# Attention scores in two 64-row halves of the PE array, with the causal mask as a matmul of its own

### What is the reference?

```python
rows = jnp.arange(Tx)
allowed = (rows[:, None] % 3 != 0) | (rows[None, :] <= rows[:, None])
for i in range(L):
    h = layernorm(x, ln1_g[i], ln1_b[i])
    q = (h @ wq[i] + bq[i]).reshape(Bx, Tx, H, hd).transpose(0, 2, 1, 3)
    k = (h @ wk[i] + bk[i]).reshape(Bx, Tx, H, hd).transpose(0, 2, 1, 3)
    v = (h @ wv[i] + bv[i]).reshape(Bx, Tx, H, hd).transpose(0, 2, 1, 3)
    att = jnp.einsum('bhqd,bhkd->bhqk', q, k) * scale
    att = jnp.where(allowed[None, None], att, neg_inf)
    att = jax.nn.softmax(att, axis=-1)
    y = jnp.einsum('bhqk,bhkd->bhqd', att, v)
    ...
```

### What was edited?

A head's stack now takes 64 rows instead of 128 (48 rows of products, one of a mask, three of the maximum): even heads lie in rows 0 to 63, odd heads in rows 64 to 127, two heads to a slot. A score tile is one matmul of 256 columns; the current item's head j is interleaved with the next item's head j^1, which lies in the other half. The causal steps are added by one matmul for both diagonal blocks. The second 128 tokens of each sequence are kept turned by one, so that both diagonal blocks have the same steps; loads of x and stores of the result are split for it. The reads of one group of stacks go from six DMAs to sixteen, those of the maxima from one to two.

```diff
-ROW_MASK = 0
 N_MASK = 43
-ROW_PROD = 64
-ROW_ALL = 112
-ROW_MAX = 113
-ROWS = 116
+ROW_ALL = 48
+ROW_MAX = 49
+ROWS = 52
+SLOTS = H // 2
+TURNED = [(slice(0, 112), slice(1, 113)), (slice(112, 127), slice(113, 128)), (slice(127, 128), slice(0, 1))]
...
+    mask = np.zeros((P, 3 * P), np.float32)
+    for r in range(2):
+        qrows[64 * r + ROW_ALL] = masked
+        krows[64 * r + ROW_ALL] = np.where(q >= P - 1, BIG, 0.0)
+        krows[64 * r + ROW_MAX:64 * r + ROW_MAX + 3] = 1.0
+        for j in range(N_MASK):
+            mask[64 * r + j, 0:P] = np.where((q[0:P] > 3 * j) & (q[0:P] < P - 1), BIG, 0.0)
+            mask[64 * r + j, P + 3 * j] = 1.0
+            mask[64 * r + j, 2 * P + j] = 1.0
...
-            for n, m, a in ((0, 3, 0), (3, 2, 1), (5, 1, 2)):
-                rows = slice(ROW_PROD + 8 * n, ROW_PROD + 8 * (n + m))
-                q = d[a, 0:1][:, :, hs, :].rearrange("n d h t -> n d (h t)")
-                sp.dma_start(qst[item.p][rows, hs, :], q.to_broadcast([m, HD, 8 * T])).then_inc(sem(f"stack_in{g}"), 16)
-                k = d[0:m, 1][:, :, hs, :].rearrange("n d h t -> n d (h t)")
-                sp.dma_start(kst[item.p][rows, hs, :], k).then_inc(sem(f"stack_in{g}"), 16)
+            ss = slice(4 * g, 4 * g + 4)
+            for r in range(2):
+                q = [d[a:a + 1, 0, r, :, ss, :].rearrange("a d s t -> a d (s t)") for a in range(3)]
+                k = [d[a:a + 1, 1, r, :, ss, :].rearrange("a d s t -> a d (s t)") for a in range(3)]
+                k01 = d[0:2, 1, r, :, ss, :].rearrange("a d s t -> a d (s t)")
+                base = 64 * r
+                for n in range(2):
+                    rows = slice(base + 16 * n, base + 16 * n + 16)
+                    sp.dma_start(qst[item.p][rows, ss, :], q[n].to_broadcast([2, HD, 4 * T])).then_inc(sem(f"stack_in{g}"), 16)
+                    sp.dma_start(kst[item.p][rows, ss, :], k01).then_inc(sem(f"stack_in{g}"), 16)
+                for n in range(2):
+                    rows = slice(base + 32 + 8 * n, base + 40 + 8 * n)
+                    sp.dma_start(qst[item.p][rows, ss, :], q[2 * n]).then_inc(sem(f"stack_in{g}"), 16)
+                    sp.dma_start(kst[item.p][rows, ss, :], k[2 - 2 * n]).then_inc(sem(f"stack_in{g}"), 16)
...
-            sp.dma_start(qst[item.p][ROW_MAX:ROW_MAX + 3, 8 * g:8 * g + 8, :],
-                         nm_rows[:, g, :]).then_inc(sem(f"max_in{g}"), 16)
+            for r in range(2):
+                sp.dma_start(qst[item.p][64 * r + ROW_MAX:64 * r + ROW_MAX + 3, 4 * g:4 * g + 4, :],
+                             nm_rows[64 * r:64 * r + 24, g, :]).then_inc(sem(f"max_in{g}"), 16)
...
+        def corners(bank):
+            return bank[:, :, :].rearrange("p a b -> p (a b)").rearrange("p (n c) -> p n c", c=P)[:, 0:4:3, :]
+
+        def score_tile(bank, item, h, a, transposed):
+            base = 64 * (h % 2)
+            rows = slice(base, base + (ROWS if transposed else ROW_MAX))
+            x, y = (kst, qst) if transposed else (qst, kst)
+            pe.matmul(bank[:, a, :], x[item.p][rows, h // 2, a * P:(a + 1) * P], y[item.p][rows, h // 2, :],
+                      start=(a == 0), stop=False, skip_group_check=True)
+
+        def score_mask(bank, h, transposed):
+            rows = slice(64 * (h % 2), 64 * (h % 2) + N_MASK)
+            if transposed:
+                return pe.matmul(corners(bank)[:, :, 0:P - 1:3], maskb[rows, 0, :],
+                                 maskb[rows, 2:3, 0:N_MASK].to_broadcast([N_MASK, 2, N_MASK]),
+                                 start=False, stop=True, skip_group_check=True)
+            return pe.matmul(corners(bank), maskb[rows, 1, :], maskb[rows, 0:1, :].to_broadcast([N_MASK, 2, P]),
+                             start=False, stop=True, skip_group_check=True)
...
-                    scores(st_ps[j % 2], k, j, True, True, True)
-                if w.next is not None and j <= 10:
-                    row_scores(w.next, j)
+                    score_tile(st_ps[j % 2], k, j, 0, True)
+                if w.next is not None:
+                    n = w.next
...
+                    score_tile(sm_ps[h % 2], n, h, 0, False)
                 if w.cur is not None:
-                    scores(st_ps[j % 2], w.cur, j, True, False, True).then_inc(sem("st_mm"), 1)
-                if w.next is not None and j in (10, 11, 12):
-                    for h in {10: (11, 12, 13), 11: (14,), 12: (15,)}[j]:
-                        row_scores(w.next, h)
+                    score_tile(st_ps[j % 2], w.cur, j, 1, True)
+                if w.next is not None:
+                    score_tile(sm_ps[h % 2], w.next, h, 1, False)
+                if w.cur is not None:
+                    score_mask(st_ps[j % 2], j, True).then_inc(sem("st_mm"), 1)
+                if w.next is not None:
+                    score_mask(sm_ps[h % 2], h, False).then_inc(sem("sm_mm"), 1)
```

More of the change, by code:

```diff
@@ L54, in constants @@
     q = np.arange(T)
+    masked = (q % 3 == 0) & (q < P)
     qrows = np.zeros((P, T), np.float32)
     krows = np.zeros((P, T), np.float32)
[L57 to L62, removed]
+    mask = np.zeros((P, 3 * P), np.float32)
[7 more added lines that the diff above has]
+            mask[64 * r + j, 2 * P + j] = 1.0
     ident = np.eye(P, dtype=np.float32)
-    tri = np.triu(np.ones((P, P), np.float32))
+    tri = np.zeros((P, 2 * P), np.float32)
+    for t in range(2):
+        at = (np.arange(P) + t) % P
+        tri[:, t * P:(t + 1) * P] = at[:, None] <= at[None, :]
     rev = np.tile(E - np.arange(E, dtype=np.float32), (P, 1))
@@ L69, in constants @@
     dump = DUMP + np.arange(NT, dtype=np.float32)[None, :] * P + np.arange(P, dtype=np.float32)[:, None]
-    return {"qrows": qrows, "krows": krows, "ident": ident, "tri": tri, "rev": rev, "dump": dump, "perm": perm}
+    return {"qrows": qrows, "krows": krows, "ident": ident, "tri": tri, "rev": rev, "dump": dump, "perm": perm,
+            "mask": mask}
 class Item:
@@ L153, in hold @@
                 eng.tensor_tensor(to, scratch[:, 0:1], scratch[:, 0:1], ALU.add)
-    parts_d = [nc.dram_tensor(f"parts_d{p}", (3, 2, HD, H, T), BF16, kind="Internal").ap() for p in range(2)]
+    parts_d = [nc.dram_tensor(f"parts_d{p}", (3, 2, 2, HD, SLOTS, T), BF16, kind="Internal").ap() for p in range(2)]
     xbuf_d = nc.dram_tensor("xbuf_d", (DUMP + NB * T, P), F32, kind="Internal").ap()
@@ L162, in _build @@
     XR = sb("x_inner", [P, NT * P])
-    qst = [sb(f"q_stack{p}", [P, H, T], BF16) for p in range(2)]
-    kst = [sb(f"k_stack{p}", [P, H, T], BF16) for p in range(2)]
+    q_stack = sb("q_stack", [P, 2, SLOTS, T], BF16)
+    k_stack = sb("k_stack", [P, 2, SLOTS, T], BF16)
+    qst = [q_stack[:, p] for p in range(2)]
+    kst = [k_stack[:, p] for p in range(2)]
+    maskb = sb("maskb", [P, 3, P], BF16)
+    experts = [sb(f"expert_rows{q}", [HALF, 16, P]) for q in range(2)]
     vpad = [sb(f"v_pad{p}", [P, 2, H, 32]) for p in range(2)]
@@ L171, in _build @@
     parts = sb("parts", [P, 3, 2 * T], BF16)
-    maxes = [sb(f"maxes{p}", [P, H, 2]) for p in range(2)]
+    maxes = [sb(f"maxes{p}", [P, 2, 2, 8]) for p in range(2)]
     nm_rest = sb("nm_rest", [P, 2, 16])
-    nm_parts = sb("nm_parts", [P, 2, 8, 16], BF16)
-    nm_rows = sb("nm_rows", [48, 2, P], BF16)
+    nm_parts = sb("nm_parts", [P, 2, 2, 8, 8], BF16)
+    nm_rows = sb("nm_rows", [P, 2, P], BF16)
     yraw = sb("yraw", [P, 2 * T])
@@ L190, in _build @@
     identb = sb("identb", [P, P], BF16)
-    trib = sb("trib", [P, P], BF16)
+    trib = sb("trib", [P, 2, P], BF16)
     onesb = sb("onesb", [P, P], BF16)
@@ L265, in run_steps @@
             step(Step(s), None)
-    N_LOADS = len(consts) + L * (6 + 2 + 1 + 4) + 5 + 3
+    N_LOADS = len(consts) + L * (6 + 4 + 1 + 4) + 5 + 3
     def xt_tile(n):
@@ L275, in expert_rows @@
     def expert_rows(q):
-        buf = (qst[0], qst[1], kst[0], kst[1])[q]
-        return buf[0:HALF, :, :].rearrange("p h t -> p (h t)").bitcast(F32).rearrange("p (n c) -> p n c", c=P)
+        if q >= 2:
+            return experts[q - 2][:, :, :]
+        buf = (q_stack, k_stack)[q]
+        return buf[0:HALF, :, :, :].rearrange("p i h t -> p (i h t)").bitcast(F32).rearrange("p (n c) -> p n c", c=P)
     def sync_tail(sp):
@@ L288, in sync_tail @@
             sp.dma_start(rows, yout[:, e % 4, :, :]).then_inc(sem(f"y_stored{e % 4}"), 16)
-        ov = out.rearrange("b (t p) c -> p (b t) c", p=P)
+        ov = out.rearrange("b (t p) c -> p b t c", p=P)
+        rows = XO[:, :].rearrange("p (b t c) -> p b t c", t=2, c=P)
         for g in range(NT // 4):
             sp.wait_ge(sem("result"), g + 1)
-            sp.dma_start(ov[:, 4 * g:4 * g + 4, :], XO[:, g * 4 * P:(g + 1) * 4 * P].rearrange("p (n c) -> p n c", c=P)
-                         ).then_inc(sem("stored"), 16)
-        sp.wait_ge(sem("stored"), 16 * (NT // 4))
+            bs = slice(2 * g, 2 * g + 2)
+            sp.dma_start(ov[:, bs, 0, :], rows[:, bs, 0, :]).then_inc(sem("stored"), 16)
```

(89 more changed lines are left out.)

9 lines of the change are left out of this document (7 added, 2 removed).

### What did one profiled run look like?

How to read it: one execution, slowest core, us unless ns; L and a number is a source line. 1 busy time by engine, 2 the same in 40 slices (tenths; PEclk the granted TensorE clock), 3 DMA queues, 4 the chain that set the end, 5 groups by cost and what they waited for, 6 DMA issues and landing times.

```text
span 1133.1 us, 24178 instructions
## 1 busy us (share of the span) xinstructions
PE 895.9 (79%) x8107; PEld 604.7 (53%) x8108; DVE 649.5 (57%) x1896; ACT 592.9 (52%) x1147; POOL 494.5 (44%) x837
## 2 busy tenths in 40 slices
PE   0169998988999999999998999999999986206900
PEld 0134565655666666666665666666666655205800
DVE  0355655455676667667766776666666522802435
ACT  0314565556666666666666666666766653002313
POOL 2222323122454555455454555454453358470064
PEclk9997788789998899889999998998988988557955
DMA  3221133233111111111111111111111000016224
GB/s 99 70 84 45 45 125 111 81 100 104 52 49 47 43 43 43 45 54 43 46 51 45 46 50 44 44 44 44 58 45 51 24 1 1 14 53 127 59 60 97
DMA packets 67907, 64.76 MB, mean 57 GB/s; under 512 B 11265, under 2 KB 55297, under 8 KB 67841
## 3 DMA queue, kind: packets, MB, share of 16 engines
q1 hardware_dynamic: 65792, 59.71, 18.3%
q0 software_dynamic: 2048, 4.20, 1.5%
HBM read 41.02 MB, written 22.09 MB: 56 GB/s over the span
## 4 chain that ended last, share of the span: by engine, by line
PE 54%; DMA 12%; SPq 11%; POOL 8%; DVE 7%; issue 6%; ACT 2%; DVEq 0%; POOLq 0%; ACTq 0%
PE sm_ps L983 11%; DMA k_stack<-parts_d 10%; PE st_ps L983 10%; PE pv_ps L997 9%; PE ma_ps L1121 5%; SPq L586 5%; PE ma_ps L1109 3%; PE mb_ps L1086 3%; POOL xbuf_d L301 3%; SPq L588 3%; POOL probs L306 3%; PE sm_ps L533 2%; PE mb_ps L1109 2%; DVE maxes L788 2%; SPq L568 2%
## 5 line engine op out<-in xcount | busy, mean ns | idle before, releaser
L788 DVE TENSOR_REDUCE maxes<-sm_ps 128x2 f32<-128x512 f32 x512 | 346.0, 683 | 162.6 <-PE sm_ps L983 159.9
L886 ACT ACTIVATE probs<-st_ps 128x512 f32<-128x512 f32 x512 | 299.0, 598 | 245.7 <-PE st_ps L983 237.7
L983 PE MATMUL sm_ps<-k_stack,q_stack 113*128 113x128 bf16 (+1 forms) x2048 | 266.8, 231 | 58.0 <-DMA k_stack<-parts_d 42.9
L983 PE MATMUL st_ps<-q_stack,k_stack 116*128 116x128 bf16 (+1 forms) x2048 | 281.6, 229 | 12.0 <-DMA k_stack<-parts_d 9.2
L983 PEld LDWEIGHTS sm_ps<-k_stack,q_stack 113*128 113x128 bf16 (+1 forms) x2048 | 131.5, 98 | 148.0 <-DMA k_stack<-parts_d 35.8
L983 PEld LDWEIGHTS st_ps<-q_stack,k_stack 116*128 116x128 bf16 (+1 forms) x2048 | 160.5, 100 | 82.5 <-issue 22.6
L997 PE MATMUL pv_ps<-probs,v_pad 128*32 128x256 f32 x2048 | 151.8, 419 | 0.1
L650 POOL TENSOR_TENSOR rs_proj<-mv_proj,eps_mh 128x2 f32<-128x2 f32 x32 | 6.2, 194 | 244.3 <-DVE mv_proj L724 244.3
L679 POOL TENSOR_TENSOR rest<-qk,parts 128x512 f32<-128x512 f32 x32 | 37.0, 1157 | 143.4 <-ACT parts L923 142.8
L1121 PE MATMUL ma_ps<-w,gel 128*128 128x128 f32 x512 | 93.8, 358 | 2.4 <-ACT gel L939 2.4
L1121 PEld LDWEIGHTS ma_ps<-w,gel 128*128 128x128 f32 x512 | 86.2, 263 | 7.5 <-ACT gel L939 3.4
(11 more groups left out here) (169 smaller groups left out, 1447.2 us busy)
## 6 DMA issues: line engine op xcount, KB each, us to landing
parts_d<-parts SPq DMA_DIRECT2D x32, 384.0 KB, 2.8
q_stack<-parts_d SPq DMA_DIRECT2D x64, 96.0 KB
k_stack<-parts_d SPq DMA_DIRECT2D x64, 96.0 KB
q_stack<-parts_d SPq DMA_DIRECT2D x64, 64.0 KB
k_stack<-parts_d SPq DMA_DIRECT2D x64, 64.0 KB
xbuf_d<-zero SPq DMA_DIRECT2D x10, 256.0 KB, 3.3
ybuf_d<-v_pad SPq DMA_DIRECT2D x32, 80.0 KB, 1.6
q_stack<-parts_d SPq DMA_DIRECT2D x64, 32.0 KB
```

Of the source, the lines that this page charges most:

```text
L788: dve.tensor_reduce(maxes[w.next.p][:, j, :], sm_ps[j % 2][:, :, :], AX.X, ALU.max).then_inc(sem("maxed"), 1)
L886: act.activation(probs[:, j % 8, :], st_ps[j % 2][:, :, :].rearrange("p a b -> p (a b)"), ACT.Exp, scale=SCALE).then_inc(sem("exp"), 1)
L983: last = pe.matmul(bank[:, a, b * P:(b + 1) * P], x[item.p][rows, h, a * P:(a + 1) * P], y[item.p][rows, h, b * P:(b + 1) * P], start=True ...
```

### What were the times without the change?

| | |
|---|---|
| time, median of 3 | 1128.52 us (1128.28 to 1134.24) |
| span of the profiled execution | 1133.1 us |
| PE, DVE, ACT, POOL busy | 895.9, 649.5, 592.9, 494.5 us |
| 550 to 650 us: PE, DVE, ACT, POOL busy | 94.43, 70.92, 67.13, 52.05 us of 100, granted clock 0.96 |
| a step there, from one transposition of maxima (L1009) to the next | 601.87 to 626.62 us, 24.75 us |
| idle time of PE ahead of scores, ended by a stack's load | 42.9 us ahead of `sm_ps`, 9.2 us ahead of `st_ps` |
| shares of the chain that ended last | PE 54%, DMA 12%, SyncE's issues 11%, POOL 8%, DVE 7% |

### Did it help?

The edit cost 8.0% of the run time.

The kernel after takes 1215.99 us (median of 4 runs, 1211.46 to 1223.14), the kernel before 1128.40 us (median of 4). The ratio on record is 1.0797, 95% interval 1.0744 to 1.0851 (the two medians divided give 1.0776). It is 8% slower. The profiled execution has a span of 1221.0 us, against 1133.1 us.

What follows compares the result with a forecast made beforehand. The prediction took TensorE and the load of the next item's stacks to set a step's pace; 1 us net from each of some 30 steps, less a few us, gave 1128 - 30 + 2, so 1100 us, between 1040 and 1165.

Steps and rivals of the forecast that it cites:

- maxima that are ready perhaps 3 us sooner: In each step, shorter scores on TensorE make the maxima ready perhaps 3 us sooner, followed by issues 1 to 4 us longer.
- the queue's terms: On the one in-order queue, sixteen issues instead of six make reads longer than 3.6 us; maxima in two issues add 0.76 us.
- The price of the issues: Sixteen issues for a group of stacks: 7.2 us instead of 3.6, or about 4.5 to 5 if bytes set the price.
- its way to the other side: Strongest way to a slower kernel: issues cost their full 7.2 us, a step 1 us longer, 1160 us; slower had 0.32.
- The second half of that sentence: In the slower case, the second group's maxima queue behind the sixteen issues and hold up head 8.
- TensorE's own part: Score matmuls of a head: if the array's halves overlap, 0.35 to 0.45 us a head instead of 0.71 us.
- Its price for the halves one after another: A head's scores without overlap: 1,366 columns against 1,024, some 0.65 us, no gain.
- 4 to 5 us a step: With the halves overlapping, 16 heads give back 4 to 5 us of a step, most of it expected lost to the queue.

### Why was the prediction wrong?

The prediction was 1100 us, 1040 to 1165, with faster as the likeliest; the measured time was 1216 us, above the range.

**The main cause of the outcome** is SyncE's queue. The change reads each group of stacks in sixteen DMAs instead of six and writes each row of maxima in two instead of one. From the maxima to the end of the group's last issue that takes 9.7 us instead of 4.5 us (medians 1.61 + 8.10 against 0.88 + 3.57), and 2.8 us of the difference are given back in a shorter stretch from there to the next first row score. This stands in the loop that sets the step: row scores, maxima, issues, landing, first row score of the next item. It was shown by putting the queue's part alone into the kernel before: sixteen reads gave a ratio of 1.0647, sixteen reads and two issues of maxima 1.0845 (1.0779 to 1.0910), against 1.0797 (1.0744 to 1.0851) for the whole change. The other way round, the kernel after with half its reads left out took 0.946 of before.

**The step that failed** is "maxima that are ready perhaps 3 us sooner". They were ready at the same time: 15.66 us from the first row score to their issue before, 15.59 us after. Everything else that the prediction needed for a gain hung on this term. With it at nothing, the queue's terms alone, 0.73 + 4.53 - 2.78 us, make a step about 2.5 us longer, and the measured mean is 2.65 us.

The term could not have been worth 3 us either. The first read of a group also waits until the store of that item's parts has landed. Its issue, in the kernel before and after, and its time to landing from the page of the kernel after (the last number; it is 2.8 us in both):

```profile
610.43 0.39 SPq L606 DMA_DIRECT2D parts_d<-parts  x1
635.53 0.40 SPq L650 DMA_DIRECT2D parts_d<-parts  x1
parts_d<-parts SPq DMA_DIRECT2D x32, 384.0 KB, 2.8
```

So the parts had landed at about 613.2 us, 0.6 us ahead of the maxima's issue at 613.84, and after the change at about 638.3, 0.1 us ahead of it (638.45). Earlier maxima could have let the reads begin at 638.3 instead of 640.09, at most 1.8 us sooner in the step shown (an estimate from these rows). The prediction named these parts and put no time to them.

Why the maxima were no sooner: the step's first two slots got longer and the next seven, up to the end of the ninth head's scores, shorter (medians 2.75 to 3.94 us, and 7.88 to 6.89 us). Two stretches of the kernel after show the first (us from start to end and in all; busy us of PE, PEld, DVE, ACT and POOL; then the granted clock, the DMA share and GB/s):

```profile
623.06:626.20 3.14, 3.14 (x27) 1.45 (x27) 2.18 (x6) 1.19 (x2) 2.61 (x5) 0.50 0.18 52
626.90:637.00 10.10, 10.10 (x103) 5.73 (x102) 8.55 (x26) 9.16 (x21) 6.68 (x10) 1.00 0.12 35
```

After a wait of 2.48 us for the stacks TensorE ran at a granted clock of 0.50, the level of 1.2 GHz, until 626.20, and at full clock afterwards; the sixteen matmuls of the weighted values took 1.93 us there. In the kernel before, behind a wait of 1.19 us, the same stretch was at full clock and they took 1.07 us. This holds for the other steps: over the first 3 us of a step the granted clock is 0.53 on average in the kernel after (below 0.75 in all of 24 steps) and 0.94 in the kernel before (below 0.75 in 4 of 24). So a lower clock at the step's beginning took back what the shorter scores gave. The Trainium skill, "TensorE: Matmul & The Clock Gate", Part 1, says that a TensorE that has idled is throttled to half its clock and then released by activity; the trace agrees with that in the step shown. The wait alone does not decide it, though: the kernel before with sixteen reads and two issues of maxima waits as long for the stacks (55.8 us in 700, against 51.6), and its steps begin at 0.80 on average, 10 of 24 below 0.75. What else in the new array's work lowers the clock, no run separates. Nor is the clock all of it: with half the reads, the wait gone and the steps beginning at 0.94, the first two slots took 2.37 us, but the next seven 7.34, and the maxima were still issued after 15.20 us. There TensorE waits for the split of the maxima (3.2 us in 600); the rest of what holds it was not settled.

**The price of the issues.** The prediction left it open between 7.2 us (by rows of a DMA) and 4.5 to 5 us (by bytes), and took a net between them. Rows were right: 16 rows cost 0.59 to 0.66 us and 8 rows 0.28 to 0.43 us at half the bytes, as before. The sixteen took 8.10 us and not 7.2, since some issues of 8 rows cost 0.43 us and about 0.04 us lies between two issues. The full issue time was named in its way to the other side, at 1 us a step and 1160 us; the mechanism was that one, its size was 2.65 us. The second half of that sentence, head 8 held up by the maxima of the second group, hardly took part: TensorE waited for maxima 5.6 us, in 3 of 24 steps.

**TensorE's own part** was right: the halves overlap, and a head fell from 0.65 to 0.43 us, within the 0.35 to 0.45 us that were estimated. (Its price for the halves one after another, 0.65 us for 1,366 columns, does not follow from its own 0.08 us for 128 columns, which gives 0.85 us; nothing hangs on it.) But 4 to 5 us a step was too much. Where the queue binds in neither kernel, with half the reads, the first nine heads with the work of their slots took 9.7 us (2.37 + 7.34) with the halves and 10.6 us (2.74 + 7.89) without: 0.1 us a head and not 0.22. VectorE needs 0.69 us for a head's maxima where TensorE now needs 0.43 us for its scores, which may be why; no run shows it. For the last heads, the change no longer puts their row scores into the stretch in which ScalarE computes gelu. In the kernel after TensorE waits there, in 700 us, 40.3 us for exp and 33.9 us for the residual's sum. These waits were not the cause of the loss: with those heads pulled forward both vanished and the ratio stayed at 1.077. With half the reads the same edit brought 1.3%, and the halves then stood 2% ahead of the old array with half its reads.

**What was missed altogether** is that the stretch behind the last issue gets shorter when the issues take longer: 5.23 to 2.45 us from there to the next first row score. That less is then left to land is likely, and was not measured by itself. The same bytes in sixteen reads in the kernel before gave 2.24 us, so it is the queue's doing and not the array's. The 5.23 us are not all landing: in the kernel before TensorE waited for the stacks in only 12 of 24 steps, by its waits from 250 to 950 us (us in total, times, longest):

```profile
PE sm_ps L983 <- DMA k_stack<-parts_d: 13.4, 12, 1.8
```

In these 12 the stretch was 5.0 us (median). In the others TensorE did not wait for the stacks, so the longer queue had some slack to use up first.

### What carries over to other kernels?

When a change cuts transfers into more and smaller ones, count the issues on their queue at the price of an issue of that shape, not at the price of the bytes, and see whether the queue stands in the loop between two steps; a shorter stage in the rest of the loop has first to pay for it. Ask also what else that stage's consumer waits for: here the store of the parts landed at nearly the same time as the maxima were ready. A gain on an engine that waits at the loop's end can be taken back by its own clock at the next step's beginning, as it was here. And an order of work that fills another engine's long stretch is part of the tuning: keep it when a stage gets faster, and judge its waits by what they end in, for removing 74 us of new waits gained nothing here while the queue bound.

### What did the runs show of the hardware?

- Matmuls of two 64-row halves into different PSUM banks start within 0.01 us of each other (627.71 and 627.71, 627.83 and 627.83), and the next pair follows 0.12 us later, where in the kernel before 256 columns alone took 0.11 us (603.30 to 603.41): two 256-column pairs and two masks in 0.43 us. The Trainium skill, "TensorEngine Tiling (Array Packing)", Key Properties, says that tiles operate independently; the trace agrees.
- The issue of a DMA on SyncE's queue is not priced by its bytes: 16 rows took 0.61 to 0.62 us at 4 KB and 0.59 to 0.66 us at 2 KB a row, 8 rows 0.28 to 0.43 us at either size, while a store of 384 KB from 128 rows took 0.39 us and a row of maxima about 0.75 us at 6 KB and 0.76 us at 12 KB.
- The Trainium skill, "DMA: Bandwidth & Descriptors", Issuing engines are not separate DMA queues, calls the time to initiate a DMA usually small relative to the DMA itself. For one DMA the trace agrees: an issue is 0.28 to 0.66 us, and behind the last one 2.45 us pass until the score that waits for it. In a row of sixteen the issues are the larger part, 8.10 us.
- The Trainium skill, "DMA: Bandwidth & Descriptors", Rules for kernel authors, also says that an outermost dimension of fewer than 16, such as a leading broadcast of two, confines a DMA to at most as many engines; no run here separates that from the count of rows.
- The granted clock from 250 to 950 us was 0.85 in the kernel after and 0.81 with the heads pulled forward, with the same matmuls and no longer wait for the stacks (51.6 and 51.9 us): removing two short waits ahead of the long one went with a lower clock and not with a longer wait.
